# The edge stage's queries: gathered as plain 2 KB rows and split on the chip, instead of gathered as split pairs of 4 KB

### What is the reference?

```python
q = (h @ Wq).reshape(n, H, DK)
k = (h @ Wk).reshape(n, H, DK)
v = (h @ Wv).reshape(n, H, DK)
e = jnp.einsum('ehd,ehd->eh', k[src], q[dst]) / np.sqrt(DK).astype(np.float32)
m = jax.ops.segment_max(e, dst, num_segments=n)
ex = jnp.exp(e - m[dst])
z = jax.ops.segment_sum(ex, dst, num_segments=n)
attn = ex / z[dst]
a = jax.ops.segment_sum(attn[:, :, None] * v[src], dst, num_segments=n)
o = a.reshape(n, DM) @ Wo
x = _layernorm(h + o, ln1_g, ln1_b)
f = jax.nn.relu(x @ W1 + b1) @ W2 + b2
return _layernorm(x + f, ln2_g, ln2_b)   # and one more: layernorm(x_in + this)
```

### What does the change do?

The projection stage no longer makes or stores the pairs; only the plain scaled queries are stored. In the edge stage the gather fetches plain rows of 2 KB into three slots, ScalarE copies them to the high part of one of two pair buffers, and VectorE subtracts to get the rest. Both are done once a group, one group ahead: ScalarE's copy stands after the third of its six weightings, VectorE's subtraction ("split") ahead of the last product. TensorE's first expansion of a group waits for the subtraction instead of the gather, and a gather waits for the subtraction two groups before it.

```diff
...
-        q_pairs = dram("q_pairs", [N, 2 * DM])
...
-            q_split = [sb(f"q_split{i}", [P, 2 * DM], f32r, st) for i in range(2)]
...
-                        sp.wait_ge(q_rest_ready, t + 1)
-                        sp.dma_start(q_pairs[rows_at(t), :], q_split[par][:, :].bitcast(f32)).then_inc(pair_stored[par], 16)
...
-                            pe.wait_ge(q_rest_ready, t - 1)
+                            pe.wait_ge(q_ready, t - 1)
...
-                        act.wait_ge(q_ready, t + 1)
-                        if late:
-                            act.wait_ge(pair_stored[par], 8 * nth(t, par) - 16)
-                        act.activation(q_split[par][:, 0:DM], q_out[par][:, :], ACT.Copy).then_inc(q_high_ready, 1)
...
-                    def rest_queries(t, par):
-                        v.wait_ge(q_high_ready, t + 1)
-                        if not isinstance(t, int) or t >= 2:
-                            v.wait_ge(pair_stored[par], 8 * nth(t, par) - 16)
-                        v.scalar_tensor_tensor(out=q_split[par][:, DM:2 * DM], in0=bank[2 + 3 * par][:, :],
-                                               scalar=1.0 / DK ** 0.5, in1=q_split[par][:, 0:DM].bitcast(f32),
-                                               op0=ALU.mult, op1=ALU.subtract).then_inc(q_rest_ready, 1)
...
-            q_pair = three("q_pair", [P, 2 * DM], f32r)
+            q_one = three("q_one", [P, DM])
+            q_pair = [sb(f"q_pair{h}", [P, 2 * DM], f32r, st) for h in range(2)]
...
-                            g.wait_ge(expanded, a.pairs(-(NSLOT - 1) * PAIRS))
+                            g.wait_ge(q_split, a.s - (NSLOT - 1))
                             g.sem_inc(issue, 1)
-                        g.indirect_dma_start(out=q_pair[a.slot][:, :].bitcast(f32), out_offset=None,
-                                             in_=q_pairs[:, :],
+                        g.indirect_dma_start(out=q_one[a.slot][:, :], out_offset=None,
+                                             in_=q_rows[:, :],
...
+                    def high_queries(a):
+
+                        act.wait_ge(q_in[a.slot], a.landed)
+                        if a.past(2):
+                            act.wait_ge(expanded, a.pairs(-PAIRS))
+                        act.activation(q_pair[a.half][:, 0:DM], q_one[a.slot][:, :], ACT.Copy).then_inc(q_high, 1)
...
-                            for m in range(1, NA):
+                            for m in range(1, 3):
+                                weigh(b, m)
+                        if f.exists:
+                            high_queries(f)
+                        if b.exists:
+                            for m in range(3, NA):
...
-                            pe.wait_ge(q_in[c.slot], c.landed)
+                            pe.wait_ge(q_split, c.s + 1)
...
-                            pe.matmul(room, expand[c.half][:, cols], q_pair[c.slot][:, 0:DM], start=True, stop=False)
-                            last = pe.matmul(room, expand[c.half][:, cols], q_pair[c.slot][:, DM:2 * DM], start=False,
+                            pe.matmul(room, expand[c.half][:, cols], q_pair[c.half][:, 0:DM], start=True, stop=False)
+                            last = pe.matmul(room, expand[c.half][:, cols], q_pair[c.half][:, DM:2 * DM], start=False,
...
+                    def rest_queries(a):
+
+                        v.wait_ge(q_high, a.s + 1)
+                        if a.past(2):
+                            v.wait_ge(expanded, a.pairs(-PAIRS))
+                        v.tensor_tensor(out=q_pair[a.half][:, DM:2 * DM], in0=q_one[a.slot][:, :],
+                                        in1=q_pair[a.half][:, 0:DM].bitcast(f32), op=ALU.subtract).then_inc(q_split, 1)
...
-                        plan = "p0 scans r0 subtract picks p1 r1 weigh expand p2 r2 own p3 r3"
+                        plan = "p0 scans r0 subtract picks p1 r1 weigh expand p2 r2 own split p3 r3"
...
+                            if p == "split" and a.exists:
+                                rest_queries(a)
...
```

More of the change, by code:

```diff
@@ L303, in build @@
             kv_stored = [sem(f"kv_stored{i}") for i in range(2)]
-            q_high_ready, q_rest_ready = sem("q_high_ready"), sem("q_rest_ready")
-            pair_stored = [sem(f"pair_stored{i}") for i in range(2)]
             tile_ready = sem("tile_ready")
@@ L342, in store @@
                             sp.wait_ge(kv_stored[1], 8 * (NT - 1))
-                            sp.wait_ge(pair_stored[1], 8 * (NT - 1))
                         sp.wait_ge(q_ready, t + 1)
@@ L375, in _ @@
                     sp.wait_ge(kv_stored[0], 16 * (NT // 2 + 1))
-                    sp.wait_ge(pair_stored[0], 16 * (NT // 2 + 1))
                 @block.tensor
@@ L499, in _ @@
                     count_tiles(1, 1)
-                    rest_queries(0, 0)
                     count_runs(0, 0)
@@ L505, in _ @@
                         count_tiles(t, t % 2)
-                        rest_queries(t - 1, 1 - t % 2)
                         count_runs(t - 1, 1 - t % 2)
@@ L521, in _ @@
                             count_tiles(t + k, k)
-                            rest_queries(t + k - 1, 1 - k)
                             count_runs(t + k - 1, 1 - k)
@@ L527, in _ @@
                     count_tiles(NT - 1, 0)
-                    rest_queries(NT - 2, 1)
                     count_runs(NT - 2, 1)
-                    rest_queries(NT - 1, 0)
                     count_runs(NT - 1, 0)
@@ L884, in build @@
                 [sem(f"{n}{i}") for i in range(NSLOT)] for n in ("q_in", "key_in", "breaks_in", "part_out"))
+            q_high, q_split = sem("q_high"), sem("q_split")
             q_clear, idx_ready, issue = sem("q_clear"), sem("idx_ready"), sem("issue")
@@ L1006, in _ @@
                         for n in range(NSLOT):
-                            g.memset(q_pair[n][:, :].bitcast(f32), 0.0).then_inc(q_clear, 1)
+                            g.memset(q_one[n][:, :], 0.0).then_inc(q_clear, 1)
                         for h in range(2):
@@ L1054, in step @@
                     def step(i, k):
-                        a, b, e = Group(i, k, AHEAD), Group(i, k, -1), Group(i, k, -BEHIND)
+                        a, b, e, f = Group(i, k, AHEAD), Group(i, k, -1), Group(i, k, -BEHIND), Group(i, k, 1)
                         if a.exists:
@@ L1069, in _ @@
                             copy_indices(Group(0, k, 0))
+                        high_queries(Group(0, 0, 0))
                         run_steps(act, step)
@@ L1276, in _ @@
                         make_expand(Group(0, 0, 0))
+                        rest_queries(Group(0, 0, 0))
                         run_steps(v, step)
```

### What did one profiled run look like?

How to read it: one execution, slowest core, us unless ns; L and a number is a source line. 1 busy time by engine, 2 the same in 40 slices (tenths; PEclk the granted TensorE clock), 3 DMA queues, 4 the chain that set the end, 5 groups by cost and what they waited for, 6 DMA issues and landing times. The chain is left out here.

```text
span 2800.8 us, 40296 instructions
## 1 busy us (share of the span) xinstructions
PE 2254.4 (80%) x7863; PEld 1326.1 (47%) x7863; DVE 2261.8 (81%) x4092; ACT 1698.6 (61%) x6103; POOL 1524.6 (54%) x1612
## 2 busy tenths in 40 slices
PE   3999999488887888888888888788886477777776
PEld 2877888244443444444444444444443244444443
DVE  6998777588877878888878888789784488888886
ACT  1333333288887888888888888789785033333333
POOL 2101110666655656566666566566661078888886
PEclk9999999699999999999999999899998599999998
DMA  5555554789898999899999899899995133333332
GB/s 141 189 184 182 187 188 182 270 318 338 308 321 285 319 317 324 309 331 318 329 323 322 314 324 319 295 330 339 318 325 156 49 105 127 120 115 130 115 114 83
DMA packets 250503, 676.61 MB, mean 242 GB/s; under 512 B 36808, under 2 KB 66805, under 8 KB 250379
## 3 DMA queue, kind: packets, MB, share of 16 engines
q0 software_dynamic: 145488, 498.99, 50.9%
q1 hardware_dynamic: 104891, 176.50, 18.7%
HBM read 590.23 MB, written 111.37 MB: 250 GB/s over the span
## 5 line engine op out<-in xcount | busy, mean ns | idle before, releaser
L1035 ACT ACTIVATE wv<-kv,zm 128x64 f32<-128x64 f32 x5040 | 1260.5, 336 | 155.6 <-issue 139.9
L994 POOL DMA_INDIRECT kv<-kv_rows,idx x840 | 889.5, 1059 | 578.9 <-ACT wv L1035 348.6
L1115 PE MATMUL twin<-wv,pick 128*128 128x512 f32 x1260 | 673.7, 643 | 184.8 <-remote 84.2
L1172 DVE TENSOR_TENSOR prod<-kv,twin 128x1024 f32<-128x1024 f32 x420 | 510.5, 1215 | 220.2 <-remote 100.3
L1188 DVE TENSOR_REDUCE score<-prod 128x16 f32<-128x1024 f32 x420 | 508.7, 1211 | 10.8
L1085 PE MATMUL twin<-q_pair,expand 128*128 128x512 f32 x840 | 429.7, 512 | 82.4 <-DVE prod L1172 46.8
L1115 PEld LDWEIGHTS twin<-wv,pick 128*128 128x128 f32 x1260 | 219.0, 195 | 412.4 <-ACT wv L1035 153.2
L1086 PE MATMUL twin<-q_pair,expand 128*128 128x512 f32 x840 | 341.4, 406 | 0.0
L564 POOL DMA_INDIRECT row_of<-starts_rows,tile_i x49 | 49.0, 1001 | 402.9 <-DVE tile_f L485 402.9
L1085 PEld LDWEIGHTS twin<-q_pair,expand 128*128 128x128 f32 x840 | 166.8, 199 | 196.2 <-issue 176.2
L1115 PE MATMUL twin<-wv_dve_tiles,pick 128*128 128x512 f32 x420 | 235.3, 645 | 0.0
(11 more groups left out here) (226 smaller groups left out, 3531.4 us busy)
## 6 DMA issues: line engine op xcount, KB each, us to landing
parts<-part_sb SPq DMA_DIRECT2D x105, 264.0 KB
kv_rows<-kv_out SPq DMA_DIRECT2D x49, 512.0 KB
q_pairs<-q_split SPq DMA_DIRECT2D x49, 512.0 KB
key_b<-key_rows SPq DMA_DIRECT2D x105, 128.0 KB
kv<-kv_rows,idx POOLq DMA_INDIRECT x840
xt<-in_x_dram SPq DMA_DIRECT2D x49, 256.0 KB
q_rows<-q_out SPq DMA_DIRECT2D x49, 256.0 KB
x_one<-in_x_dram SPq DMA_DIRECT2D x49, 256.0 KB
```

The source lines that it names most:

```text
L994: g.indirect_dma_start(out=kv[a.slot][:, n, :], out_offset=None, in_=kv_rows[:, :], in_offset=bass.IndirectOffsetOnAxis(ap=idx[a.slot][:, ...
L1035: last = act.activation(wv[n][:, cols], kv[b.slot][:, n, DM + h * DK:DM + (h + 1) * DK], ACT.Copy, scale=zm[b.slot][:, n, h:h + 1])
L1115: pe.matmul(SUMS[b.half][:, :], pick[b.half][:, n, :], wv[n][:, :], start=n == 0, stop=n == GT - 1).then_inc(sums_done, 1)
L1172: v.tensor_tensor(out=prod[q % 2][:, :].rearrange("p (t d) -> p t d", t=2), in0=kv[c.slot][:, 2 * q:2 * q + 2, 0:DM], in1=EXPANDED[q % 2][ ...
```

### How long did it take before?

| | |
|---|---|
| time, median of 3 runs | 2784.7 us |
| the profiled execution | 2802.57 us, span 2800.8 us |
| busy in the span: TensorE, VectorE, ScalarE, GpSimd | 80%, 81%, 61%, 54% |
| gathers (software queue) | 498.99 MB, 50.9% of the DMA engines' span |
| other transfers (hardware queue) | 176.50 MB, 18.7% |
| projection stage | about 60 to 500 us |
| edge stage | about 520 to 2100 us |

### What happened to the run time?

Run time went up by 2.9%.

The kernel takes 2855.44 us (median of 10 runs, 2845.72 to 2884.35) against 2780.87 us before (2763.57 to 2818.73, 10 runs beside them): 1.0286 times the time of before, 95% interval 1.025 to 1.0322. The profiled execution took 2865.47 us, its span is 2863.7 us.

A forecast was written before the change was run, and what follows sets the result against it. The prediction expected ScalarE to take over as the edge stage's limit at about 14.8 us a group instead of 15.15: 0.34 us a group won, 36 us in all, giving 2749 us; it predicted 2750 us, range 2690 to 2800.

The forecast's parts named there:

- The projections gain nothing: Projections: TensorE is busy 424.18 of 440 us, so the removed store, copy and subtraction are off the path; counted as nothing.
- a closed loop of transfers and weighting: Edge stage: gathers wait 216.2 us in 1000 for ScalarE, products 59.7 for something remote; fewer bytes save at most 86 us.
- the forecast's 321 GB/s: Edge stage: the transfer rate at which a 15.15 us group moves 4.86 MB, giving at most 0.82 us saved a group.
- Halving the gather takes 0.26 MB off a group: Edge stage, query gather: 0.26 MB less, at most 0.82 us a group, 86 us over 105 groups.
- The copy costs about 575 ns, the subtraction about 0.61 us: Edge stage: ScalarE's 128x512 copy costs like the 575 ns evacuation, VectorE's subtraction about 0.61 us, for which VectorE has room.
- ScalarE becomes the limit at 14.81 us: Edge stage: 12.74 us busy, 1.49 us idle not to be had back, and the copy; 0.34 us a group won, 36 us.
- The strongest way to slower: Edge stage: ScalarE already sets the pace, so the copy costs 61 us, 2846 us; over 2% slower had chance 0.09.
- The milder form beside it: Edge stage: the new order of copy, subtraction and first expansion holds TensorE, which works in order; no size or own chance.

### Why was the prediction wrong?

The forecast was 2750 us, some 1% faster; the kernel became 2.9% slower. The main cause is the place of the new work: ScalarE's copy, VectorE's subtraction and TensorE's first expansion hang on each other, in positions where the change lets them come late. With the same copy and subtraction merely put earlier in the two engines' orders, so that VectorE stood 1.9 us in 1000 before the subtraction and TensorE 10.5 before its expansions (28.6 and 110.8 with the change), the kernel took 1.0095 and, beside the change on one chip, 1.0036 times the time of before, against 1.0286 and 1.0216 for the change: 0.018 to 0.019, some 50 us, goes with the place alone (some 30 us by the medians of all runs on that one chip, 2823.41 against 2853.88).

What makes up the rest, the 1.0095 and 1.0036 that are left, isn't shown. With the short gather and neither copy nor subtraction the kernel took 0.992, so the early placing lies 0.012 to 0.018 above that, 30 to 50 us. With ScalarE's copy alone it was 0.995, which leaves VectorE's subtraction, and that wasn't run by itself; but with both operations in the places of the change, and the subtraction not waiting for the copy, the kernel took 2763.21 us beside 2766.27 before, so the work need not cost that much.

A rival that no run separates is TensorE's granted clock. In the runs behind the ratios on that one chip its mean was 0.931 to 0.936 with the change, 0.939 to 0.943 in the early placing and 0.942 to 0.948 before. In one group of the trace the clock fell to 0.50 after TensorE had stood 3.17 us, and over 1000 us of the edges it was under 0.6 in 112 (73 before), so the held expansions may be what lowers it. But the clock varies without the change too: other runs of the kernel before on that chip, at 0.932 to 0.936, took 2823.0 to 2846.68 us, near the change's 2835.33 to 2865.0. At 0.932 itself the change took 2865.0 and the early placing 2829.51 us, one run each, so the place seems to count at equal clock as well. Point by point:

- *The projections gain nothing.* Missed by a little: the edge stage began 10.8 us earlier. What of the removed work did that wasn't tried.
- *The edge stage is a closed loop of transfers and weighting, with DMA at 0.92, so a group gets shorter by the time of the bytes taken off.* The second half failed. The loop is there: gathers of keys and values waited 260.9 us in 1000 for ScalarE's weighting, 216.2 before. But with the short gather alone the time fell by 0.008 (0.0017 to 0.0144), half of it from the projections, and in the profiled executions the edge stage got 8 us shorter, where the 0.137 MB a group that were really saved would be 45 us at the forecast's 321 GB/s. And after the change, with the DMA share below 0.1 in 51 of 1000 us (7 before), VectorE's products still wait 59.8 us for something "remote", as before (59.7). A busy share of 0.92 was no proof of a limit. The Trainium skill, "Perfetto Trace Analysis", section "Identifying the Most-Contended Engine", says that the occupancy of the 16 DMA engines misleads, and to take the use of the memory's bandwidth instead. As to the share this case agrees, with 0.992 for the smaller gather; the rate, by which the forecast priced the bytes, missed here as well.
- *Halving the gather takes 0.26 MB off a group.* Mis-sized: 14.40 MB in 105 groups are 0.137 MB. The forecast counted 128 rows, while a group has only as many as it has runs of edges; the gather leaves out rows whose index is out of bounds, and by the bytes (0.137 MB in rows of 2 KB) some 67 of the 128 were moved.
- *The copy costs about 575 ns, the subtraction about 0.61 us.* Nearly right: 620 and 686 ns.
- *ScalarE becomes the limit at 14.81 us, the sum of its work, its "issue" idle time and the copy.* This step failed. ScalarE's busy time in 500 us fell from 420.44 to 406.15 us. The idle time taken as fixed, 98.4 us before the weightings, shrank to 41.4; what grew was its wait before the exponentials, 54.7 to 124.8 us, 102 of them until the difference of scores that they read was done. With the copy alone on ScalarE the kernel took 0.995, so ScalarE had room for it.
- *The strongest way to slower: the copy paid in full, 2846 us.* Near the measured time by luck, for another reason, as the copy alone shows. The milder form beside it, the new order of copy, subtraction and first expansion holding TensorE, had no price in the forecast, and that is the term that was missing: the early placing, which changes nothing else, gave 0.018 to 0.019 back. In the trace TensorE's expansions waited 103.4 us in 1000 for the subtraction, and the sums, the second expansion and the turned scores behind them came late. The Trainium skill, "TensorE: Matmul & The Clock Gate", section "Step-by-step: what each phase is for", says that matmuls stay in program order and only weight loads are pulled ahead; a timeline after the change agrees for the matmuls: none behind the held expansion started in the 3.17 us that TensorE stood before 1522.07.
- *What closes the chain.* Two theories were tried: that TensorE's wait alone costs, or that VectorE's second wait for ScalarE alone does. Without TensorE's wait the kernel took 1.002 and on another chip 1.0111 times the time of before; without VectorE's wait for the copy it took 2763.21 us beside 2766.27 (four runs), though TensorE, which then waited for the copy itself, still stood 99.8 us in 1000 before its expansions. So neither wait alone makes the loss, and taking either away gave about half of it or more back. By the order of the program and the timeline, the exponentials wait for the scans, the scans for the turned scores behind TensorE's held expansion, that for the subtraction, the subtraction for the copy, and the copy comes three weightings after the exponentials. That this loop set the pace is argued, not shown: without VectorE's wait it was still closed, through TensorE's wait for the copy, and the loss was gone. How the 50 us divide between the links stays open, since the runs without TensorE's wait differ by 0.009.

### What carries over to other kernels?

Work that fits into an engine's idle time is not free if it stands between two engines that were independent at that point: count, for each new wait, which in-order work stands behind it, and whether the chain comes back to its beginning within one step. Put a preparing step as early in each engine's order as its inputs allow; here the same two operations cost some 50 us less (30 by all runs on one chip) a few microseconds earlier in the step. An engine's idle time before an instruction isn't its cost: TensorE stood nearly as long in a run that lost nothing. And before a gather is made smaller, count the rows that really move.

### What did the runs show of the hardware that wasn't expected?

Before the change already, ScalarE has stretches in which its instructions come 0.71 us apart instead of a quarter (5.36 us for 22). The timeline of ScalarE before, with the gap before each in brackets:

```profile
1510.48 3.85 ACT L1035 ACTIVATE wv<-kv,zm 128x64 f32<-128x64 f32 x15
1514.50 0.35 ACT L1035 ACTIVATE wv<-kv,zm 128x64 f32<-128x64 f32 x1 [0.17 <-issue]
1515.21 0.35 ACT L1035 ACTIVATE wv<-kv,zm 128x64 f32<-128x64 f32 x1 [0.37 <-issue]
1515.93 0.35 ACT L1035 ACTIVATE wv<-kv,zm 128x64 f32<-128x64 f32 x1 [0.36 <-issue]
1516.64 5.36 ACT L1035 ACTIVATE wv<-kv,zm 128x64 f32<-128x64 f32 x22 [0.37 <-issue]
```

The windows of the same microseconds (stretch, its length, busy us of PE, PEld, DVE, ACT and POOL with instructions, TensorE's granted clock, DMA share, GB/s):

```profile
1514.00:1515.00 1.00, 1.00 (x3) 0.50 (x4) 0.80 (x1) 0.68 (x3) 0.69 (x2) 1.00 1.04 405
1515.00:1516.00 1.00, 1.00 (x4) 0.51 (x3) 0.29 (x1) 0.42 (x2) 0.56 (x1) 1.00 1.02 399
1516.00:1517.00 1.00, 1.00 (x5) 0.63 (x4) 0.23 (x1) 0.63 (x3) 0.00 (x0) 1.00 1.07 297
```

They fall where the DMA share is at its fullest, here 1.02 to 1.07. From 1050 to 2050 us there are 101 such gaps of 0.30 to 0.45 us before the change, and 73% of them lie in a microsecond with a share of 1.00 or more, which 36% of the microseconds have. The gap before weightings shrank after the change, where the share fell to 0.85 (98.4 to 41.4 us in 1000). Whether the one brings about the other wasn't tried. A 128x512 copy on ScalarE took 620 ns from the gathered row and 575 ns in the evacuation of the sums.
